# Layer 3 attention of a four-layer Flamingo block: ACT begins the two small transfers of maxima of each group, and SP stores the next batch's queries one step sooner

## The diff under test

The two transfers of maxima go from SP's loop to the end of ACT's `take_max`, and the store of the next batch's queries is called at g == 3 in place of g == 4. SP's loop thus no longer waits for `mts_ready`.

```diff
--- before.py
+++ after.py
@@ -972,12 +972,6 @@
-            def maxima(n):
-                sp.wait_ge(mts_ready, n + 1)
-                for part in range(2):
-                    sp.dma_start(QS2[64 + part:65 + part, 4 * (n % KVH):4 * (n % KVH) + 4, :].bitcast(F32),
-                                 MTS[4 * part:4 * part + 4, n % 2, :]).then_inc(qm_in[n % 2], 16)
-
             def store(b):
                 sp.wait_ge(q_cut, KT * b + KT)
                 if b:
@@ -994,8 +988,7 @@
                 queries(half)
             for n in range(NG):
                 b, g = divmod(n, KVH)
-                maxima(n)
-                if g == 4 and b < B - 1:
+                if g == 3 and b < B - 1:
                     store(b + 1)
                 if g == 5 and b < B - 1:
                     sp.wait_ge(q_stored, 32 * (b + 2))
@@ -1114,6 +1107,9 @@
                 nc.scalar.copy(MTS[0:8, n % 2, :], bank[0:8, :]).then_inc(mts_ready, 1)
                 act.wait_ge(mts_ready, n + 1)
                 act.sem_inc(e_free, 1)
+                for part in range(2):
+                    nc.scalar.dma_start(QS2[64 + part:65 + part, 4 * (n % KVH):4 * (n % KVH) + 4, :].bitcast(F32),
+                                        MTS[4 * part:4 * part + 4, n % 2, :]).then_inc(qm_in[n % 2], 16)
```

## The program it belongs to

```python
# B, S, QH, KVH, D, G = 4, 512, 32, 8, 16, 4
def _L2_xattn_ref(q, k, v):            # q = layernorm(x), k = v = ctx_512
    qh = q.reshape(b, s, KVH, G, D).transpose(0, 2, 3, 1, 4)
    kh = k.reshape(b, s, KVH, D).transpose(0, 2, 1, 3)
    vh = v.reshape(b, s, KVH, D).transpose(0, 2, 1, 3)
    scores = jnp.einsum('bkgsd,bktd->bkgst', qh, kh) * (1.0 / jnp.sqrt(jnp.float32(D)))
    attn = jax.nn.softmax(scores, axis=-1)
    out = jnp.einsum('bkgst,bktd->bkgsd', attn, vh)
    return out.transpose(0, 3, 1, 2, 4).reshape(b, s, E)
x = x + jnp.tanh(g_xattn[2]) * _L2_xattn_ref(_layernorm(x), ctx_512, ctx_512)
```

## Where the time went without the edit

| what | value |
|---|---|
| median of three executions | 4769.33 us |
| the profiled execution: time, span | 4763.48 us, 4760.6 us |
| busy over the whole span: PE, DVE, ACT, POOL | 82%, 49%, 27%, 12% |
| the attention's stretch, 1384 to 1910 us: PE, DVE, ACT, POOL busy, of 526.0 us | 465.10, 345.53, 325.88, 108.88 us |
| granted clock and DMA share, 1450 to 1480 us | 1.00, 0.20 |
| the same, 1480 to 1510 us | 0.90, 0.79 |
| the same, 1510 to 1540 us | 0.98, 0.01 |
| the same, 1630 to 1660 us | 0.89, 0.11 |
| the same, 1750 to 1780 us | 0.89, 0.40 |
| store of the queries (`qx<-QHL`), issue to landing, median | 6.6 us |
| load of the queries (`QS<-qx`), issue to landing, median and longest | 17.8, 35.5 us |

### Profiler output for the unedited kernel

How to read it: one execution, slowest core, us unless ns; L and a number is a source line. 1 busy time by engine, 2 the same in 40 slices (tenths; PEclk the granted TensorE clock), 3 DMA queues, 4 the chain that set the end, 5 groups by cost and what they waited for, 6 DMA issues and landing times.

```text
span 4760.6 us, 44135 instructions
## 1 busy us (share of the span) xinstructions
PE 3913.7 (82%) x11846; PEld 1845.4 (39%) x11847; DVE 2334.6 (49%) x3619; ACT 1266.0 (27%) x2380; POOL 576.3 (12%) x522
## 2 busy tenths in 40 slices
PE   2298988964748889389969998998998999999999
PEld 0143433431324444156534443443443444444444
DVE  7787877144566666211145555555555555111111
ACT  1101010021226666122223333333333333010110
POOL 6000000000012221211131111111111111000000
PEclk6699999976869999699979999999999999999999
DMA  2121211220042442345560000000000000221221
GB/s 109 61 75 53 75 54 61 70 116 3 0 71 43 62 63 24 133 142 165 167 215 28 28 28 28 28 28 22 28 28 28 28 26 23 90 82 67 88 79 53
DMA packets 94569, 305.62 MB, mean 64 GB/s; under 512 B 12456, under 2 KB 23848, under 8 KB 87468
## 3 DMA queue, kind: packets, MB, share of 16 engines
q1 hardware_dynamic: 86192, 279.21, 19.8%
q0 software_dynamic: 8320, 25.71, 1.7%
HBM read 267.61 MB, written 36.74 MB: 64 GB/s over the span
## 4 chain that ended last, share of the span: by engine, by line
PE 54%; issue 26%; DVE 10%; DMA 4%; POOL 3%; ACT 1%; SPq 1%; DVEq 0%; POOLq 0%; ACTq 0%
PE BM L338 6%; PE BR L338 6%; PE BS L349 6%; PE BS L1709 5%; PE BM L1678 5%; PE BM L1693 4%; PE BR L1737 4%; DVE AR L1820 2%; PE BT L1059 2%; PE BR L1414 2%; PE BM L1403 2%; PE BR L1403 2%; PE BS L1049 2%; POOL AR L283 2%; PE BT L1722 1%
## 5 line engine op out<-in xcount | busy, mean ns | idle before, releaser
L349 PE MATMUL BS<-AR 128*128 128x512 f32 x1024 | 452.8, 595 | 31.9 <-DVE X L393 31.9
L338 PE MATMUL BM<-XT,AR 128*128 (+1 forms) x1024 | 463.9, 596 | 11.7 <-ACT XT L238 5.5
L338 PE MATMUL BR<-XT,AR 128*128 (+1 forms) x1024 | 460.3, 592 | 0.0
L1843 DVE SCALAR_TENSOR_TENSOR X<-BR,AR,X 128x512 f32 x256 | 192.2, 751 | 322.1 <-PE BR L1737 308.4
L385 DVE TENSOR_TENSOR AR<-AR,BR 128x512 f32<-128x512 f32 x128 | 87.9, 687 | 506.7 <-PE BR L338 495.6
L1693 PE MATMUL BM<-AR 128*128 128x512 f32 x390 | 206.5, 671 | 133.4 <-DVE AR L1823 133.4
L349 PEld LDWEIGHTS BS<-AR 128*128 128x128 f32 x1024 | 191.9, 190 | 287.6 <-issue 229.6
L366 ACT ACTIVATE AR<-BM 128x512 f32<-128x512 f32 x128 | 76.4, 597 | 833.7 <-PE BM L338 833.5
L338 PEld LDWEIGHTS BM<-XT,AR 128*128 128x128 f32 x1024 | 195.0, 191 | 258.6 <-issue 258.6
L338 PEld LDWEIGHTS BR<-XT,AR 128*128 128x128 f32 x1024 | 194.6, 190 | 244.9 <-issue 244.9
L1709 PE MATMUL BS<-AR 128*128 x512 | 249.0, 609 | 19.1 <-ACT AR L1776 17.8
(11 more groups left out here) (309 smaller groups left out, 5588.7 us busy)
## 6 DMA issues: line engine op xcount, KB each, us to landing
AR<-l_w_dram SPq DMA_DIRECT2D x128, 512.0 KB, 3.3
AR<-l_w_dram SPq DMA_DIRECT2D x42, 768.0 KB, 4.9
AR<-l_wq_dram SPq DMA_DIRECT2D x66, 448.0 KB, 3.3
AR<-w2h SPq DMA_DIRECT2D x16, 1024.0 KB, 4.8
QS<-qx SPq DMA_DIRECT2D x32, 512.0 KB, 17.8
AR<-l_w_dram SPq DMA_DIRECT2D x16, 1024.0 KB, 4.8
AR<-mh SPq DMA_DIRECT2D x66, 192.0 KB, 3.3
AR<-l_w_dram SPq DMA_DIRECT2D x8, 1408.0 KB
```

The source lines that it names most:

```text
L338: last = nc.tensor.matmul(bank.rearrange("p (a n) -> p a n", a=1), w[:, kt, a, :], XT[:, ds(b & 1, 1), kt, :], start=kt == 0, stop=kt == K ...
L349: last = nc.tensor.matmul(bank, f.HIDDEN[:, u, st * P:(st + 1) * P], f.DOWN[:, u, :], start=u == 0, stop=u == f.units - 1)
L1843: nc.vector.scalar_tensor_tensor(out=xb, in0=bank, scalar=RS3[:, u * ST + st:u * ST + st + 1], in1=xb, op0=ALU.mult, op1=ALU.add).then_inc ...
```

## Measured

Change in run time: +0.85%.

The changed kernel takes 4809.18 us (median of six executions, 4800.66 to 4809.64) where the kernel before takes 4767.39 us (4764.35 to 4769.49, six executions). The ratio is 1.0085, with a 95% interval of 1.0072 to 1.0098: 42 us slower. The forecast was 4748 us, 21 us faster than the 4769 us of before.

A forecast was written before the change was run, and what follows sets the result against it. The prediction took PE to set the attention's pace, losing time mostly to late maxima. From 4769 us it took off 30 us recovered and added 9 us for ACT's issues, giving 4748 us, range 4729 to 4772 us.

The forecast's parts named there:

- What bounds the stage: In the attention, PE was said to set the pace, busy for 465 of 526 us.
- maxima stuck among the loads make PE stand: In SP's queue, late maxima behind the next batch's query loads were said to cost PE 26.9 us of waits.
- The loads begin 5 to 6 us sooner: On SP's queue, key and query loads were to begin 5 to 6 us sooner, about the length of the stall.
- the 1474.5 us forecast: Start of the loads on SP's queue: store's wait ends at 1467.25 us, plus 6.6 us for landing.
- Second halves gain, as SP is free half a group sooner: For loads of the second halves, SP was to be free about half a group sooner; no separate time given.
- The maxima, out of SP's queue, no longer wait for the loads: Moving the maxima to ACT, with loads starting sooner, was to bring back 30 of the 35 us.
- Some 35 us could be recovered: In the attention stage, 26.9 us of PE's waits plus 8 us at lower granted clock were counted as recoverable.
- the 8 us put down for it: PE time lost to the lower granted clock after waits: 2 to 3 us each, 8 us for the stage.
- ACT's price, 9 us for 31 groups: ACT's two issues were to delay its next exponential by 0.35 us and PE by about 0.3 us a group.
- a way to the slower side, 4786 us: PE pays 1.21 us in 31 groups, 37 us; only 20 us come back; slower by over 0.2% had chance 0.13.

## Afterwards

### Why the prediction was wrong

**The main cause.** The change took away SP's wait for each group's maxima, and with it the order that this wait kept. SP had begun each load of keys and queries 1.3 us behind one group's maxima and 12.65 us or more ahead of the next ones. Without the wait the loads began ahead of that first group's maxima: by 4.9 us where the first half of a batch's queries is loaded, by 8.8 us where the second half is. A load keeps the DMA engines busy for some 22 us, and small transfers caught in it land near its end. Counted from the start of a load, and read at the first of each kind, the kernel before had its late maxima landing after 25.2 us and needed them after 18.2 us at a first half, and after 25.6 and 24.1 us at a second. In the changed kernel the two are 19.9 and 10.8 us at a first half, 23.6 and 14.6 us at a second. So PE stood for 9.1 to 9.4 us six times, and its waits for maxima went from 30.7 to 59.8 us in all. Of the 29.1 us more, 21.5 us came at the three second halves (from 6.0 to 27.5 us) and 7.0 us at the first (from 20.9 to 28.0 us). With SP's wait and the store's old step put back, ACT still issuing, the kernel took 4767.89 us, as before the change (ratio 1.0006); with SP issuing everything on one queue and only the loads moved ahead of the maxima, it took 4820.94 us. The start of the loads is what costs.

**What bounds the stage, and that maxima stuck among the loads make PE stand: right.** With the loads left out, no wait for maxima was left but the first of the stage, in either form.

**The loads begin 5 to 6 us sooner: right in size, and read the wrong way.** They began 7.20 us after the store, 5.8 us sooner than the 12.97 us of before. By the trace's own clock that is 1478.15 us in place of 1480.22, and not the 1474.5 us forecast, as the changed stage begins 2.2 us later and its groups are longer. The prediction counted this as a gain, as the loads would end sooner by the length of the stall. It followed only the maxima that were late in the trace, and never placed those of one group earlier against the new start, although the profile had them at 1478.92 us, right ahead of the loads. That is the first step that failed: the waits at the first halves were to go and grew by 7.0 us.

**Second halves gain, as SP is free half a group sooner: wrong, and the costliest step.** They had been nearly free, with waits for the maxima of 1.52, 1.49 and 2.97 us. The loads began ahead of the maxima of one group earlier here too, by 8.8 us, and the waits became as long as the first halves', 9.08, 9.08 and 9.29 us.

**The maxima, out of SP's queue, no longer wait for the loads: wrong.** While a load on SP's queue, q1, fills the DMA engines, ACT's queue, q10, waits beside it: in the 7 us after the maxima's issue the times of q1's packets came to 108.1% of the 16 engines and q10 had no packet, and its first came 11 us after the issue. Their own queue did help. With the same early start the maxima landed after 14.3 to 14.6 us on it and after 19.4 to 19.8 us on SP's at the first halves, after 14.2 to 14.4 and 15.4 to 16.0 us at the second, and 21.3 us less was waited. But it was no bypass. The Trainium skill, "DMA: Bandwidth & Descriptors", section "Issuing engines are not separate DMA queues", says that transfers of different issuing engines run on the same 16 DMA engines and interleave; the trace agrees, with 4 packets of q10 beside 49 of q1 from 1494 to 1495 us. The Trainium skill, the same page, section "Queues, rings and completion order", has each DMA engine take turns between its queues by whole packets. No run here shows how long such a turn is. With each transfer of the loads cut in four the maxima of the first halves landed in 10.7 to 11.7 instead of 14.3 to 14.6 us and those of the second halves still in 14.3 to 14.6, but the cut also let fewer of the load's transfers go out ahead of the maxima at the first halves.

**Some 35 us could be recovered: too much.** All loads together, waits and what follows them, cost the kernel before 23.7 us, by the run that leaves them out (4742.66 against 4766.35 us). The three long stalls are 25.6 us of group time for 20.9 us of waits, so what follows a stall came to 4.7 us and not to the 8 us put down for it, and the short waits at the second halves, 6.0 us, lengthened their groups by only 1.2 us. After the first stall, in which PE had stood for 7.02 us, the granted clock was 0.50 from 1505 to 1510 us, so a lower clock behind a stall is there; over a window of 30 us it is also 0.94 and 0.97 at a place without any wait, at no cost in PE time.

**ACT's price, 9 us for 31 groups: right.** Without loads, ACT's issues made the kernel 8.3 us slower (4750.99 and 4742.66 us) and the stage in the traces 10.9 us longer, by a group of 14.33 instead of 13.95 us: 0.38 us for two issues that take 1.22 us. The rest doesn't show in the length of a group. The prediction also named a way to the slower side, 4786 us: the whole 1.21 us paid in every group, and maxima that still wait behind the loads for the same DMA engines, so that only 20 us come back. Its first half isn't what happened. Its second half is, and more strongly than it said: nothing came back, and 29.1 us of waits were added.

**The sum.** The waits grew by 29.1 us (59.8 - 30.7), and ACT's issues lengthen the stage by 10.9 us: 40.0 of the 40.8 us by which it grew.

### What to carry to other kernels

Before a wait is taken from a queue's loop, ask what order it kept. Here a wait for a small, urgent transfer also held back a big one, and without it the big one started at a bad place in the period. For each bulk transfer lay the urgent ones beside its new start, all of them and not just the one that is late today: when each goes out, and when it is needed. A second queue shortens the wait behind a load that fills the DMA engines, from 19.4 to 14.3 us at best here and by 1 to 2 us at other places, but it doesn't take the wait away.

### What the runs showed of the hardware

- A transfer of 8 KB on a queue of its own had its first packet served 11 us after its issue and landed after 14.2 to 14.6 us while another queue was loading 2.5 MB. Without any load its landing was hidden behind the work.
- On the same queue as the load it landed 24.7 to 25.9 us after the load's start, whether it went out 4.9, 8.7, 12.65 or 14.2 us behind that start.
- Cutting the load's transfers in four changed the landing on its own queue for the first halves (10.7 to 11.7 us) and not for the second. Whether by their size or by how many had gone out before isn't known.
- Two transfers issued by ACT take 1.22 us of its queue, as on SP, but cost the pipeline 0.38 us a group.
- A stall of PE of 7.02 us cost 8.73 us; the granted clock was 0.50 over the 5 us after it.
